# Attention layer on one core: division and lower halves on VectorE, small group-norm steps on GpSimd, a new order over key tiles

## The chip, the cores and the metric

One core of a Trainium2 chip runs the whole program, two layers one after the other, in one launch. The metric is the device time in microseconds (us) of one execution. The engines are PE (TensorE; PEld is its weight load), DVE (VectorE), ACT (ScalarE), POOL (GpSimd) and SP (SyncE, which only issues DMAs here).

## The reference, cut to what matters

Layer 0, the one that the change touches, for 16 images of 256 channels and 32 x 32 = 1024 pixels, 4 heads of 64 channels:

```
xn  = group_norm(x, 8 groups) * weight + bias
qkv = qkv_w @ xn + qkv_b                       # 768 x 1024 per image
a   = softmax(q^T k / 8)                       # 1024 x 1024 per head
o   = v a^T                                    # 64 x 1024 per head
out = x + p_w @ o + p_b
```

Layer 1 (depthwise convolution, linear attention in windows, two linear layers) reads layer 0's output from memory. All is in fp32. To have fp32's precision from matmuls, each operand is split into an upper half (rounded to a shorter format, names ending in _u) and a lower half (the rest, _l), and a product is three matmuls: upper by upper, upper by lower, lower by upper.

## The kernel before, in words

**Tiling.** All of layer 0 for one image stays in SBUF. For each image the engines walk through 4 heads h and, in each, 8 key tiles j of 128 keys; "tile (h, j)" below is one such step. Each engine has its own instruction stream, written out by the same loops (`image`, L440 and its like on each engine), and they meet by semaphores. The first and last image are written separately, images 1 to 14 are a hardware loop.

**A tile.** PE makes the scores of 128 keys by 1024 queries (`scores`, L367: four matmuls of 512 columns, stacked operands key1/qry1 and key2/qry2, which hold upper and lower halves one below the other). ACT takes the exponential out of PSUM (`probs`, L517: p_f), then rounds it (p_u). POOL computes the lower half p_l = p_f - p_u (`lower_probs`, L805). Two tiles later (LAG) PE weighs the values with them (`weigh`, L382: six matmuls into the accumulator av, of which the last two need p_l).

**The maxima of the next head.** While head h is being weighed, PE makes for head h+1 the scores the other way round, 128 queries by 1024 keys, eight times (`row_scores`, L342: two matmuls, below "a row product"), and DVE takes the maximum of each row out of PSUM (`row_max`). PE then turns the eight columns of maxima (`turn_max`), and DVE places them in qry2 (`place_max`). `MAX_AT` says at which tile j each of the eight row products stands. For head 3 the next head is head 0 of the next image.

**The other work, by tile.** `V_AT`: the value products and their split; the lower half v_lo on DVE. `QK_AT`: the query and key products of one pair of heads (12 matmuls each), copied by ACT (qk_u), lowered by DVE (qk_l), then stacked into key1, qry1, key2 and qry2 by DMAs that SP issues (`stack1`, four of 256 KB for a head, and `stack2`, two). `QK_AT[1]` is for heads 2 and 3 of this image, `QK_AT[0]` for heads 0 and 1 of the next. `STATS_AT`, `GROUP_AT`, `RSTD_AT`, `AFFINE_AT`: the statistics of the next image's group norm, on instructions of 128x2 elements. `NORM_AT`: ACT writes xn_u and xn_f, and the lower half xn_l follows. At j = 1 ACT takes the logarithm of the last head's sums out of av, at j = 2 DVE copies its result (`copy_out`), and every second head ACT makes the reciprocals (rec). Then o_n is divided by its sums (o_n times rec), rounded (o_u, DVE), lowered (o_l), and projected at `PROJ_AT`, which DVE adds to yt (`add_projection`); SP stores yt and loads the next image's input into it.

**PSUM slots.** All products but av share three PSUM slots in turn, in the order that `products0` lists. A product can start only when the third product before it has been read by its engine:

```
def __getitem__(self, name):
    turn, slot = divmod(self.at[name], len(self.slots))
    return Product(*self.slots[slot], turn, self.loops)
```

Every engine executes its stream in order, so an instruction that waits holds back all behind it. In `image` of PE, a tile is: scores, row products, turning, value products, weighing, and then qk products, group products, projections. Weighing at tile j = 0 of a head (which stands at (h, 2)) waits for `copy_out` and the logarithm, and in head 0 also for v_lo:

```
if needed(4 * b + h):
    pe.wait_ge(av_copied, 4 * b + h)
    pe.wait_ge(ln_ready, 4 * b + h)
```

The first row product of a head waits for its stacked copies:

```
if i == 0:
    pe.wait_ge(stacked1[h % HEADS0], 4 * DMA * (b + h // HEADS0 + 1))
```

Of the kernel before, what the change touches and what calls it, by code (L numbers as in the profile page):

```python
# [94 lines left out]
class Slots:  # L95
# [14 lines left out]
def layer0(nc, x, vectors, qkv_wT, p_wT, y):  # L110
    B, C, N = x.shape
# [14 lines left out]
    with ExitStack() as ctx:  # L126
# [171 lines left out]
        def _(pe):  # L298
# [57 lines left out]
            def turn_max(sl, h):  # L356

                for i in range(5, 8):
                    it = sl["max", h, i]
                    pe.wait_ge(it.free, it.filled)  # L360
# [260 lines left out]
        def _(dve):  # L621
# [74 lines left out]
            def group_spread(sl, images):  # L696

                n = GN_OPS * (images - 1)
# [4 lines left out]
                it = sl["group", False]  # L703
                dve.wait_ge(it.free, it.filled)
                gn(nc.vector.tensor_tensor(dev[:], mv[:, :, 0], gmean[:], ALU.subtract))
                dve.wait_ge(gn_made, n + 7)
                gn(nc.vector.tensor_tensor(newton[:], dev[:], dev[:], ALU.mult))
                dve.wait_ge(gn_made, n + 8)
                gn(nc.vector.tensor_tensor(spread[:], newton[:], mv[:, :, 1], ALU.add))
# [8 lines left out]

            def group_affine(images):

                n = GN_OPS * (images - 1)
                dve.wait_ge(rstd_ready, 2 * images)
                gn(nc.vector.tensor_tensor(newton[:], rstd[:], rstd[:], ALU.mult))
                dve.wait_ge(gn_made, n + 11)
                gn(nc.vector.tensor_tensor(dev[:], newton[:], gvar[:], ALU.mult))
                dve.wait_ge(gn_made, n + 12)
                gn(nc.vector.tensor_scalar(newton[:], dev[:], -0.5, 1.5, ALU.mult, ALU.add))
                dve.wait_ge(gn_made, n + 13)
                gn(nc.vector.tensor_tensor(dev[:], newton[:], rstd[:], ALU.mult))
                dve.wait_ge(gn_made, n + 14)  # L730
                gn(nc.vector.tensor_tensor(gn_a[:], dev[:], gnw, ALU.mult))
                dve.wait_ge(gn_made, n + 15)
                nc.vector.tensor_tensor(newton[:], gmean[:], gn_a[:], ALU.mult).then_inc(shift_made, 1)
                dve.wait_ge(shift_made, images)
                gn(nc.vector.tensor_tensor(gn_c[:], gnb, newton[:], ALU.subtract))

# [21 lines left out]
            def image(b, sl, first=False, last=False):  # L758
                for h in range(HEADS0):
                    for j in range(JT):  # L760
# [14 lines left out]
                        if not last:  # L775
                            if (h, j) == STATS_AT:
                                image_stats(b + 2)
                            if (h, j) == GROUP_AT[0]:
                                group_spread(sl, b + 2)
                            if (h, j) == GROUP_AT[1]:  # L780
                                group_var(sl, b + 2)
                            if (h, j) == AFFINE_AT:
                                group_affine(b + 2)
# [9 lines left out]
                        if j == OUT_AT and h % 2 == 0 and not (first and h == 0):  # L793
                            upper_out(2 * b + h // 2)
# [3 lines left out]
            upper_out(2 * B)  # L798
# [5 lines left out]
        def _(pool):  # L804
# [10 lines left out]
            def divide(pairs):  # L815

                pool.wait_ge(av_copied, 2 * pairs)
                pool.wait_ge(rec_ready, pairs)
                nc.gpsimd.tensor_tensor(o_n[:], o_n[:], rec[:], ALU.mult).then_inc(o_n_ready, 1)  # L820

            def lower_out(pairs):
                pool.wait_ge(o_u_ready, pairs)
                nc.gpsimd.tensor_tensor(o_l[:], o_n[:], o_u[:].bitcast(F32), ALU.subtract).then_inc(o_l_ready, 1)

            def lower_normed(images, t):

                n = CT * (images - 1) + t
                pool.wait_ge(xn_f_ready, n + 1)
                nc.gpsimd.tensor_tensor(xn_l[:, t, :], xn_f[:], xn_u[:, t, :].bitcast(F32),  # L830
                                        ALU.subtract).then_inc(xn_l_ready, 1)
# [21 lines left out]
            pool.sem_inc(consts_made, 1)  # L853
            const(nc.gpsimd.memset(v_on[:].bitcast(F32), 1.0))
            const(nc.gpsimd.memset(v_lo[:].bitcast(F32), 0.0))
            pool.sem_inc(v_ones, 1)
            lower_normed(1, 0)
            lower_normed(1, 1)
            pool.wait_ge(bias_made, 1)

            def image(b, sl, first=False, last=False):
                for h in range(HEADS0):
                    for j in range(JT):
                        lower_probs(b, sl, h, j)
                        if j == OUT_AT and h % 2 == 0 and not (first and h == 0):
                            divide(2 * b + h // 2)
                            lower_out(2 * b + h // 2)
# [787 lines left out]
```

## Time and profile before

| what | value |
|---|---|
| median of 3 runs | 3013.3 us (3012.98 to 3013.32) |
| the profiled execution | 3013.95 us |
| its span, first to last instruction | 3012.2 us |
| PE busy | 2654.4 us (88%) |
| PEld busy | 2111.9 us (70%) |
| DVE busy | 1916.4 us (64%) |
| ACT busy | 1937.8 us (64%) |
| POOL busy | 1856.7 us (62%) |
| mean granted TensorE clock | 0.955 |
| HBM traffic over the span | 29 GB/s |

A busy share is an average over both layers.
### The profile page before, as it was taken

To read this page: it belongs to the slowest core of one execution; us is meant where nothing else is said; L and a number is where in the kernel's file an instruction comes from. 1 tells how busy PE (TensorE), PEld (TensorE's weight loads), DVE (VectorE), ACT (ScalarE), POOL (GpSimd) and SP (SyncE) were. 2 spreads that over 40 slices of the span, in tenths; PEclk is the share of its full clock that TensorE was granted. 3 is DMA by queue.
4 is the path that set the end of the run, shared out by engine and by line. 5 is a ranking of instruction groups with operands and counts; after the bars stand their busy time and mean duration, and the time that the engine had idled before them with its cause. 6 is when DMAs were issued, how large, how long until landed. Compare 5 with 4: busy or idle time off the path is not lost. (4 is left out here: it accounts for less than half of the span.)

```text
span 3012.2 us, 36894 instructions
## 1 busy us (share of the span) xinstructions
PE 2654.4 (88%) x12136; PEld 2111.9 (70%) x12136; DVE 1916.4 (64%) x2013; ACT 1937.8 (64%) x2104; POOL 1856.7 (62%) x810
## 2 busy tenths in 40 slices
PE   4999999999999999999999999995698988989897
PEld 3777777777777777777777777774476777777676
DVE  3655646556465564655646556453788898888983
ACT  3666666666666666666666666663467677676764
POOL 2677677776777767777677776775235344453444
PEclk8999999999999999999999999997798989989899
DMA  3124222242222422224222242222010111101100
GB/s 98 43 65 111 70 63 70 64 110 70 63 70 65 109 70 63 70 60 114 70 63 70 61 112 70 49 70 83 15 43 29 42 42 42 42 28 42 42 29 29
DMA packets 56128, 189.35 MB, mean 63 GB/s; under 512 B 8083, under 2 KB 10390, under 8 KB 56086
## 3 DMA queue, kind: packets, MB, share of 16 engines
q1 hardware_dynamic: 56086, 188.80, 23.2%
q8 instruction: 25, 0.41, 0.1%
q14 instruction: 17, 0.14, 0.0%
HBM read 54.55 MB, written 33.55 MB: 29 GB/s over the span
## 5 line engine op out<-in xcount | busy, mean ns | idle before, releaser
L812 POOL TENSOR_TENSOR p_l<-p_f,p_u 128x1024 fp32r<-128x1024 f32 x512 | 1222.2, 2399 | 571.0 <-ACT p_u L531 568.8
L526 ACT ACTIVATE p_f<-slot 128x1024 f32<-128x1024 f32 x512 | 524.6, 1025 | 474.7 <-PE slot L379 471.4
L646 DVE TENSOR_REDUCE neg_max<-slot 128x1 f32<-128x1024 f32 x512 | 598.1, 1214 | 133.6 <-PE slot L352 132.9
L531 ACT CAST p_u<-p_f 128x1024 fp32r<-128x1024 f32 x512 | 537.6, 1050 | 16.2
L352 PE MATMUL slot<-key,qry 128*128 128x512 f32 x1024 | 315.7, 411 | 84.2 <-DVE yt L679 27.0
L398 PE MATMUL av<-p_l,v_on 128*128 128x512 f32 x1024 | 332.2, 406 | 43.4 <-POOL p_l L812 42.5
L377 PE MATMUL slot<-qry,key 128*128 128x512 f32 x1024 | 328.3, 402 | 14.8 <-DVEq L717 11.0
L393 PE MATMUL av<-p_u,v_on 128*128 128x512 f32 x1024 | 332.7, 406 | 5.2 <-DVE o_n L664 5.2
L1567 POOL TENSOR_SCALAR q_w<-q_w 128x1024 f32<-128x1024 f32 x32 | 88.4, 2765 | 403.0 <-ACT q_w L1247 403.0
L395 PE MATMUL av<-p_u,v_lo 128*128 128x512 f32 x1024 | 327.5, 401 | 0.0
L379 PE MATMUL slot<-qry,key 128*128 128x512 f32 x1024 | 321.9, 395 | 0.0
L352 PEld LDWEIGHTS slot<-key,qry 128*128 128x128 f32 x1024 | 183.4, 190 | 176.3 <-ACT p_f L526 39.0
L1373 DVE SCALAR_TENSOR_TENSOR conv<-y_pad,tap,conv 128x1024 f32<-128x1024 f32 x224 | 288.1, 1286 | 16.0 <-ACT conv L1212 11.2
L398 PEld LDWEIGHTS av<-p_l,v_on 128*128 128x128 f32 x1024 | 190.8, 191 | 110.1 <-POOL p_l L812 67.6
L377 PEld LDWEIGHTS slot<-qry,key 128*128 128x128 f32 x1024 | 191.8, 191 | 62.5 <-DVEq L717 11.6
L395 PEld LDWEIGHTS av<-p_u,v_lo 128*128 128x128 f32 x1024 | 195.7, 191 | 46.3
L379 PEld LDWEIGHTS slot<-qry,key 128*128 128x128 f32 x1024 | 194.7, 190 | 46.7
L393 PEld LDWEIGHTS av<-p_u,v_on 128*128 128x128 f32 x1024 | 183.6, 190 | 54.5 <-issue 10.1
L1144 PE MATMUL slot<-v,k_w 128*128 128x130 f32 x512 | 92.3, 347 | 117.5 <-ACT k_w L1281 117.5
L504 ACT ACTIVATE qk_u<-slot,vecs 128x1024 fp32r<-128x1024 f32 x64 | 71.4, 1116 | 170.2 <-PE slot L304 170.2
L664 DVE COPY o_n<-av 64x1024 f32<-64x1024 f32 x64 | 77.9, 1217 | 158.4 <-PE av L398 158.0
L1144 PEld LDWEIGHTS slot<-v,k_w 128*128 128x128 f32 x512 | 86.8, 257 | 120.9 <-ACT k_w L1281 119.6
(172 smaller groups left out, 5018.6 us busy)
## 6 DMA issues: line engine op xcount, KB each, us to landing
qry<-qk_u SPq DMA_DIRECT2D x128, 256.0 KB, 4.8
key<-qk_u SPq DMA_DIRECT2D x128, 256.0 KB, 4.7
xt<-in_x SPq DMA_DIRECT2D x16, 1024.0 KB, 7.0
yt<-in_x SPq DMA_DIRECT2D x16, 1024.0 KB, 4.9
key<-qk_l SPq DMA_DIRECT2D x64, 256.0 KB, 5.0
qry<-qk_l SPq DMA_DIRECT2D x64, 256.0 KB, 4.5
layer_out<-yt SPq DMA_DIRECT2D x16, 1024.0 KB, 4.8
y_in<-layer_out SPq DMA_DIRECT2D x16, 1024.0 KB, 4.9
```

Of the source, the lines that this page charges most:

```text
L352: mm = nc.tensor.matmul(out[:, n], qry1[:, h % HEADS0, i * P:(i + 1) * P], key1[:, h % HEADS0, n], start=True, stop=True)
L377: nc.tensor.matmul(out[:, n], key1[:, h, jj], qry1[:, h, n], start=True, stop=False)
L379: mm = nc.tensor.matmul(out[:, n], key2[:, s, jj], qry2[:, s, n], start=False, stop=True)
L393: nc.tensor.matmul(av[:, n], upper, p_u[:, r, n], start=(j == 0), stop=False)
L395: nc.tensor.matmul(av[:, n], lower, p_u[:, r, n], start=False, stop=False)
L398: mm = nc.tensor.matmul(av[:, n], upper, p_l[:, r, n], start=False, stop=(j == JT - 1))
L526: nc.scalar.activation(p_f[:, g % WHOLE_RING, :], src[:], ACT.Exp, scale=SCALE).then_inc(it.free, 1)
L531: nc.scalar.copy(p_u[:, g % RING, :], p_f[:, g % WHOLE_RING, :]).then_inc(p_u_ready, 1)
L646: nc.vector.tensor_reduce(neg_max[:, i:i + 1], src[:], AX.X, ALU.max, negate=True).then_inc(it.free, 1)
L812: nc.gpsimd.tensor_tensor(p_l[:, g % RING, :], p_f[:, g % WHOLE_RING, :], p_u[:, g % RING, :].bitcast(F32), ALU.subtract).then_inc(p_l_rea ...
L1144: mm = nc.tensor.matmul(o[:, at_:at_ + P + 2], k_w[:, n, t * P:(t + 1) * P], v, start=(i == 0), stop=(i == len(mine) - 1))
L1373: nc.vector.scalar_tensor_tensor(out=image_view(to), in0=y_pad[:, t, dy:dy + SIDE, dx:dx + SIDE], scalar=tap[:, t, 3 * dy + dx:3 * dy + dx ...
```

## The change

- The division (`divide`), o_l (now in `split_out`) and xn_l (`lower_normed`) go from POOL to DVE: six instructions of 128x1024 elements an image, as tensor_tensor with two SBUF inputs.
- `group_spread` and `group_affine` (ten instructions of 128x2) go from DVE to POOL; DVE keeps the copy of the mean and the variance.
- The row products stand at j = 0, 1, 2, 3, 3, 4, 4, 5 instead of 2, 2, 2, 3, 3, 4, 4, 5.
- qk products: (0, 2), (0, 4) instead of (0, 4), (0, 6), and (2, 4), (2, 5) instead of (2, 4), (2, 6).
- Group norm of the next image: statistics (0, 7) instead of (0, 3), group products (1, 1), (1, 3) instead of (0, 5), (0, 7), the affine step (1, 4) instead of (1, 1), normalising (1, 6) to (2, 1) instead of (1, 2) to (1, 5).
- Division (2, 7) and (0, 7), o_u and o_l (3, 0) and (1, 0), all at j = 5 of heads 2 and 0 before; projections at (3, 6), (3, 7), (1, 6), (1, 7) instead of (3, 0), (3, 1), (1, 0), (1, 1).
- `turn_max` waits for the newest maximum in each slot, which is the same for the new order.

```diff
-MAX_AT = (2, 2, 2, 3, 3, 4, 4, 5)
+MAX_AT = (0, 1, 2, 3, 3, 4, 4, 5)
 TURN_AT = 6
 V_AT = ((0, 0), (0, 1))
-QK_AT = {1: ((0, 4), (0, 6)), 0: ((2, 4), (2, 6))}
-STATS_AT, GROUP_AT, RSTD_AT, AFFINE_AT = (0, 3), ((0, 5), (0, 7)), (1, 0), (1, 1)
-NORM_AT = (((1, 2), (1, 3)), ((1, 4), (1, 5)))
-EMPTY_AT, RECIPROCAL_AT, OUT_AT = 1, 2, 5
-PROJ_AT = {1: ((3, 0), (3, 1)), 0: ((1, 0), (1, 1))}
+QK_AT = {1: ((0, 2), (0, 4)), 0: ((2, 4), (2, 5))}
+STATS_AT, GROUP_AT, RSTD_AT, AFFINE_AT = (0, 7), ((1, 1), (1, 3)), (1, 4), (1, 4)
+NORM_AT = (((1, 6), (1, 7)), ((2, 0), (2, 1)))
+LOWER_AT = ((2, 0), (2, 2))
+EMPTY_AT, RECIPROCAL_AT = 1, 2
+DIVIDE_AT, OUT_AT = {1: (2, 7), 0: (0, 7)}, {1: (3, 0), 0: (1, 0)}
+PROJ_AT = {1: ((3, 6), (3, 7)), 0: ((1, 6), (1, 7))}
...
         @block.vector
...
+            def divide(pairs):
+
+                dve.wait_ge(av_copied, 2 * pairs)
+                dve.wait_ge(rec_ready, pairs)
+                nc.vector.tensor_tensor(o_n[:], o_n[:], rec[:], ALU.mult).then_inc(o_n_ready, 1)
+
-            def upper_out(pairs):
+            def split_out(pairs):
                 dve.wait_ge(o_n_ready, pairs)
                 nc.vector.tensor_copy(o_u[:], o_n[:]).then_inc(o_u_ready, 1)
+                dve.wait_ge(o_u_ready, pairs)
+                nc.vector.tensor_tensor(o_l[:], o_n[:], o_u[:].bitcast(F32), ALU.subtract).then_inc(o_l_ready, 1)
+
+            def lower_normed(images, t):
+
+                n = CT * (images - 1) + t
+                dve.wait_ge(xn_f_ready, n + 1)
+                nc.vector.tensor_tensor(xn_l[:, t, :], xn_f[:], xn_u[:, t, :].bitcast(F32),
+                                        ALU.subtract).then_inc(xn_l_ready, 1)
...
-            def group_spread(sl, images):
+            def group_copy(sl):
...
+                            for t in range(CT):
+                                if (h, j) == LOWER_AT[t]:
+                                    lower_normed(b + 2, t)
...
+                        for pair in range(2):
+                            if not (first and pair == 0):
+                                if (h, j) == DIVIDE_AT[pair]:
+                                    divide(2 * b + pair)
+                                if (h, j) == OUT_AT[pair]:
+                                    split_out(2 * b + pair)
...
         @block.gpsimd
...
-            def divide(pairs):
...
-            def lower_out(pairs):
...
-            def lower_normed(images, t):
...
+            def group_spread(sl, images):
+
+                n = GN_OPS * (images - 1)
+                it = sl["group", False]
+                pool.wait_ge(it.free, it.filled)
+                nc.gpsimd.tensor_tensor(dev[:], mv[:, :, 0], gmean[:], ALU.subtract).then_inc(gn_made, 1)
...
+            def group_affine(images):
+
+                n = GN_OPS * (images - 1)
+                pool.wait_ge(rstd_ready, 2 * images)
+                nc.gpsimd.tensor_tensor(newton[:], rstd[:], rstd[:], ALU.mult).then_inc(gn_made, 1)
...
                         lower_probs(b, sl, h, j)
-                        if j == OUT_AT and h % 2 == 0 and not (first and h == 0):
-                            divide(2 * b + h // 2)
-                            lower_out(2 * b + h // 2)
-                        for t in range(CT):
-                            if NORM_AT[t][1] == (h, j) and not last:
-                                lower_normed(b + 2, t)
+                        if not last:
+                            if (h, j) == GROUP_AT[0]:
+                                group_spread(sl, b + 2)
+                            if (h, j) == AFFINE_AT:
+                                group_affine(b + 2)
```

## Rows read from the trace of the kernel before

**Rows 1.** Busy time by stretches of one image: us, busy of each engine, clock, DMA share.

```profile
400.00:525.60 125.60, 117.18 (x512) 91.18 (x510) 71.48 (x71) 82.81 (x83) 90.48 (x38) 0.99 0.29 75
```

**Rows 2.** The waits of PE in one image: us in total, times, longest.

```profile
PE av L398 <- POOL p_l L812: 2.8, 2, 1.6
PE slot L352 <- DVE yt L679: 1.9, 1, 1.9
PE slot L352 <- ACT p_f L526: 1.1, 1, 1.1
PE slot L352 <- DVE v_lo L638: 1.0, 1, 1.0
PE slot L377 <- DVEq L717: 0.8, 1, 0.8
PE slot L352 <- DVE neg_max L646: 0.7, 2, 0.4
```

**Rows 3.** Timeline of PE: two following tiles without further products.

```profile
499.62 0.63 PE L377 MATMUL slot<-qry,key 128*128 128x512 f32 x2
...
501.93 0.63 PE L377 MATMUL slot<-qry,key 128*128 128x512 f32 x2
```

**Rows 4.** Timeline of PE behind the longest wait of an image.

```profile
483.68 1.20 PE L352 MATMUL slot<-key,qry 128*128 128x512 f32 x4 [1.93 <-DVE yt L679]
...
488.85 1.07 PE L352 MATMUL slot<-key,qry 128*128 128x512 f32 x4
```

**Rows 5.** Two microseconds of that stretch: busy of each engine, clock.

```profile
485.00:487.00 2.00, 2.00 (x6) 1.58 (x7) 2.00 (x3) 0.00 (x0) 0.98 (x1) 0.59 0.99 350
```

**Rows 6.** Timeline of PE, tiles (0, 1) to (0, 2).

```profile
443.93 0.63 PE L393 MATMUL av<-p_u,v_on 128*128 128x512 f32 x2
...
449.25 0.65 PE L393 MATMUL av<-p_u,v_on 128*128 128x512 f32 x2
```

**Rows 7.** Groups of instructions by line, to 2140 us: busy us, mean ns, idle before.

```profile
L812 POOL TENSOR_TENSOR p_l<-p_f,p_u 128x1024 fp32r<-128x1024 f32 x512 | 1222.2, 2399 | 571.0 <-ACT p_u L531 568.8
...
L664 DVE COPY o_n<-av 64x1024 f32<-64x1024 f32 x64 | 77.9, 1217 | 158.4 <-PE av L398 158.0
...
L668 DVE CAST o_u<-o_n 128x1024 fp32r<-128x1024 f32 x32 | 22.1, 691 | 79.2 <-POOL o_n L820 79.2
```

**Rows 8.** Timeline of POOL, then of DVE, in the same 5 us.

```profile
464.02 2.41 POOL L812 TENSOR_TENSOR p_l<-p_f,p_u 128x1024 fp32r<-128x1024 f32 x1 [3.64 <-ACT p_u L531]
...
466.38 2.41 POOL L820 TENSOR_TENSOR o_n<-o_n,rec 128x1024 f32<-128x1024 f32 x1
...
464.49 1.95 DVE L705 TENSOR_TENSOR dev<-mv,gmean 128x2 f32<-128x2 f32 x1
...
466.48 2.33 DVE L707 TENSOR_TENSOR newton<-dev 128x2 f32<-128x2 f32 x1
```

**Rows 9.** Timeline of DVE and of POOL near 2955 us (layer 1).

```profile
2954.45 2.56 DVE L1424 TENSOR_TENSOR k_w<-k_in,knw 128x2304 f32<-128x2304 f32 x1
...
2955.26 3.98 POOL L1573 TENSOR_TENSOR q_w<-q_f,q_w 128x1024 f32<-128x1024 f32 x1
```

**Rows 10.** Timeline of POOL before the first image: a small instruction.

```profile
1.86 0.31 POOL L847 TENSOR_SCALAR_AFFINE_SELECT group_mean<-group_mean 128x128 f32<-128x128 f32 x1
```

**Rows 11.** Timeline: PE's first matmul behind a qk product, and DVE's work on it.

```profile
460.63 0.62 PE L377 MATMUL slot<-qry,key 128*128 128x512 f32 x2
...
461.98 1.28 DVE L628 SCALAR_TENSOR_TENSOR qk_l<-slot,vecs,qk_u 128x1024 fp32r<-128x1024 f32 x1 [2.11 <-ACT qk_u L504]
```

**Rows 12.** Timeline of PE before the first image: last qk matmul, first row product.

```profile
37.35 0.40 PE L304 MATMUL slot<-xn_u,qkv_l 128*128 128x512 f32 x1
...
47.23 5.53 PE L352 MATMUL slot<-key,qry 128*128 128x512 f32 x12 [9.48 <-DMA key<-qk_l]
```

**Rows 13.** Timeline of PE in the first image, tile (1, 2).

```profile
107.79 1.22 PE L393 MATMUL av<-p_u,v_on 128*128 128x512 f32 x2 [3.59 <-DVE o_n L664]
...
113.65 0.63 PE L393 MATMUL av<-p_u,v_on 128*128 128x512 f32 x2
```

More of the change, by code:

```diff
@@ L103, in __init__, with slot_of @@
         self.at = {name: before + k for k, name in enumerate(order)}
+    def slot_of(self, *name):
+        return self.at[name] % len(self.slots)
     def __getitem__(self, name):
@@ L356, in turn_max @@
             def turn_max(sl, h):
-                for i in range(5, 8):
-                    it = sl["max", h, i]
+                newest = {sl.slot_of("max", h, i): sl["max", h, i] for i in range(JT)}
+                newest.pop(sl.slot_of("maxT", h), None)
+                for it in newest.values():
                     pe.wait_ge(it.free, it.filled)
@@ L702, in group_spread @@
                 nc.vector.tensor_copy(gmean[:], src[:, 0:CT]).then_inc(it.free, 1)
[L703 to L709, printed above, removed]
             def group_var(sl, images):
@@ L717, in group_var @@
                 dve.sem_inc(it.free, 1)
[L719 to L735, printed above, removed]
             dve.wait_ge(weights_in, 3 * DMA)
@@ L746, in _ @@
             image_stats(1)
-            group_spread(head_slots, 1)
+            group_copy(head_slots)
             group_var(head_slots, 1)
-            group_affine(1)
+            lower_normed(1, 0)
+            lower_normed(1, 1)
             lower_qk(head_slots, 1, 0, 0)
@@ L826, in lower_normed @@
-            def lower_normed(images, t):
[L828 to L831, printed above, removed]
+            def group_spread(sl, images):
[3 more added lines that the diff above has]
+                nc.gpsimd.tensor_tensor(dev[:], mv[:, :, 0], gmean[:], ALU.subtract).then_inc(gn_made, 1)
+                pool.wait_ge(gn_made, n + 7)
+                nc.gpsimd.tensor_tensor(newton[:], dev[:], dev[:], ALU.mult).then_inc(gn_made, 1)
+                pool.wait_ge(gn_made, n + 8)
+                nc.gpsimd.tensor_tensor(spread[:], newton[:], mv[:, :, 1], ALU.add).then_inc(gn_made, 1)
@@ new lines, in group_affine @@
+            def group_affine(images):
+                n = GN_OPS * (images - 1)
+                pool.wait_ge(rstd_ready, 2 * images)
+                nc.gpsimd.tensor_tensor(newton[:], rstd[:], rstd[:], ALU.mult).then_inc(gn_made, 1)
+                pool.wait_ge(gn_made, n + 11)
+                nc.gpsimd.tensor_tensor(dev[:], newton[:], gvar[:], ALU.mult).then_inc(gn_made, 1)
+                pool.wait_ge(gn_made, n + 12)
+                pool.sem_inc(waited, 1)
+                nc.gpsimd.tensor_scalar(newton[:], dev[:], -0.5, 1.5, ALU.mult, ALU.add).then_inc(gn_made, 1)
+                pool.wait_ge(gn_made, n + 13)
+                nc.gpsimd.tensor_tensor(dev[:], newton[:], rstd[:], ALU.mult).then_inc(gn_made, 1)
+                pool.wait_ge(gn_made, n + 14)
+                nc.gpsimd.tensor_tensor(gn_a[:], dev[:], gnw, ALU.mult).then_inc(gn_made, 1)
+                pool.wait_ge(gn_made, n + 15)
+                nc.gpsimd.tensor_tensor(newton[:], gmean[:], gn_a[:], ALU.mult).then_inc(shift_made, 1)
+                pool.wait_ge(shift_made, images)
+                nc.gpsimd.tensor_tensor(gn_c[:], gnb, newton[:], ALU.subtract).then_inc(gn_made, 1)
@@ L853, in _ @@
             pool.sem_inc(consts_made, 1)
+            group_spread(head_slots, 1)
+            group_affine(1)
             const(nc.gpsimd.memset(v_on[:].bitcast(F32), 1.0))
@@ L856, in _ @@
             pool.sem_inc(v_ones, 1)
-            lower_normed(1, 0)
-            lower_normed(1, 1)
             pool.wait_ge(bias_made, 1)
```

17 lines of the change are left out of this document (3 added, 14 removed).

## The prediction

> **What bounds the kernel now.** The page comes first: layer 0 takes some 2080 of 3012 us with PE as its busiest engine, and layer 1 isn't touched. The busy time by stretches of one image shows what a steady image costs: 125.6 us, the same to 0.1 us in seven stretches of it, with PE busy for 117.2 and POOL, ACT and DVE each for less than 91 [rows 1]. So PE sets the pace, and the change can give only what PE waits for. The waits of PE in one image name it: p_l 2.8, the addition to yt 1.9, p_f 1.1, v_lo 1.0, gvar 0.8 and neg_max 0.7, in sum 8.3 us [rows 2]. By their places in the timeline they lie at tiles (3, 0) and (2, 0) for p_l, (1, 2) for yt, (2, 2) for p_f, (0, 2) for v_lo and (1, 0) for gvar.
>
> The timeline of PE gives the pace: a tile that is only ten matmuls of 512 columns lasts 2.31 us, 0.233 each [rows 3]. Hence a row product for a maximum (two matmuls) is 0.47, a projection (six) 1.4, a qk product (twelve) 2.8, the turning of the maxima 0.12.
>
> One more item hides in busy time. Behind the 1.9 us wait, 14 matmuls take 5.17 us instead of 3.26 [rows 4], and the clock there is 0.59, between 2.4 and 1.2 GHz [rows 5]: 1.9 us. At (0, 2) PE needs 5.32 us for sixteen matmuls, 3.73 at its pace, so 1.6 in waits where the list has 1.0 [rows 6]. An image is thus 8.3 + 0.6 + 1.9 = 10.8 us of loss and 114.8 of work. 10.8 is what the new losses must stay below.
>
> **What the change removes.** Six POOL instructions of 2.4 us an image (two divisions, two o_l, two xn_l) leave POOL, 14.4 of its 90.5 us [rows 1, 7]; p_l is alone there, but for ten tiny steps. On DVE those steps cost far more than their size: a 128x2 instruction took 1.95 and the next 2.33 us, each ending within 0.03 us of the end of the POOL instruction beside it (466.43 and 468.79), the second of these queued behind the first [rows 8]. This is a lock. It works the other way too: a POOL instruction that started while DVE read two SBUF inputs took 3.98 us instead of 2.4 [rows 9].
>
> Row by row of the list: the p_l waits go, as nothing precedes p_l but small steps; gvar goes, as DVE loses its locked steps; yt goes with its 1.9 us of clock, for the projections now lie at tiles 6 and 7, with no row product directly behind the first and no group_affine ahead of the addition on DVE; p_f and neg_max go, as one row product stands at each of tiles 0, 1, 2 instead of three at tile 2. POOL's small steps have no row of their size; the nearest, a 128x128 one, took 0.31 [rows 10], the other end is a p_l's 2.4 [rows 7]. I take 0.3: seven of them behind p_l of (1, 4) are 2.1 us, in front of tiles that last 2.8 to 3.9 us against p_l's 2.4, so free. Two waits come to POOL: group_spread for DVE's mean at (1, 1), with p_l of (1, 2) queued behind it and wanted at (1, 4) only, and group_affine for ACT's rstd, ready by then. The only thing left is the loss at (0, 2).
>
> **What it adds**, tile by tile on PE, each a wait for a slot (the third product before) or a flag:
> (0, 0): the row product takes the slot of the second projection, 0.93 us of scores behind it; its addition takes 1.3 (as long as qk_l, the same form [rows 11]), and starts and flags take 0.3: 0.65.
> (0, 2): weighing waits for copy_out, queued on DVE behind v_lo. From the end of the v product to weighing it is 5.3 us now [rows 6]. The work between shrinks from sixteen matmuls to twelve: 2.5 lost instead of 1.6.
> (0, 3): the second row product takes the slot of the qk product of (0, 2). qk_l is ready 2.6 us behind such a product (460.63 to 463.26 [rows 11]), PE arrives after 1.4: 1.3.
> (1, 0) and (3, 0): head products start at tile 0, so the copies key1 and qry1 must have landed by then. Before the first image this path stands bare: last qk matmul handed over by 37.58, row product at 47.23, so 9.65 us for ACT, DVE, SP's four issues and landing [rows 12]. The qk product ends at (0, 4); PE has 2.8 + 2.45 + 2.33 + 0.93 = 8.5 us of work: 1.1 lost. The other ends at (2, 5), with 2.45 + 2.33 + 0.93 = 5.7: **3.9 lost**. Before, it ended at (2, 6) and was wanted at (3, 2), with 12 us of work between. On SP nothing else is in the way: stack2 of head 3 is gone by (2, 1), the store and load of yt, now 6 tiles later, by (2, 3).
> (1, 2): POOL and DVE meet. The division gets through in (0, 7). In (1, 0) DVE does the maximum, o_u (0.7 [rows 7]) and then o_l, which waits for o_u's flag; p_l is queued and takes its 2.4 us first, as in [rows 8]. Then o_l (1.2, as 2304 columns take 2.56 [rows 9]), the maximum of (1, 1), the mean and copy_out (1.2 [rows 7]) follow. PE wants copy_out 1.4 us behind the last weighing of the head. The queue ends 2.1 us too late. If the lock cost nothing, 0.4.
> Here a rule of the Trainium skill is weighed. The two rows show the lock with instructions of two SBUF inputs; of the cast o_u, with one, they show nothing. "SBUF — State Buffer", section "SBUF: two separate sides", says that the pair of ports is held exclusively for a whole instruction, also by a one-input VectorE instruction in a two-port mode. By that o_u holds p_l back as well and the wait is 2.8, some 10 us over all images; the sum stands without it.
> (3, 2) has the same chain, but its row product comes 3.9 us late and POOL is idle by then: 0.2, covered by the slower clock.
> (2, 0) to (2, 3): ACT has two normalisations, a logarithm and a reciprocal in three tiles, its second xn_f also waits for DVE's first xn_l, and the xn_l steps meet p_l once: 0.4, between 0 and 1.1, p_f's wait now. (2, 7): slot of the qk product, 0.25.
> Idle in sum: 0.65 + 2.5 + 1.3 + 1.1 + 2.1 + 0.4 + 0.25 + 3.9 = 12.2.
> Clock: behind a 3.59 us wait, 14 matmuls took 5.86 us, 2.6 too many [rows 13]; behind 1.9 us, 1.9 [rows 4], and the image's mean of 0.99 [rows 1] leaves none for its shorter waits. So 2.6 at (3, 0), 1.9 at (0, 2) and nothing at (1, 2) are 4.5; the bounds are 0 and 6.4, with 1.9 at (1, 2) too.
>
> **The sum.** 12.2 + 4.5 = 16.7 against 10.8: 5.9 us an image. It holds for 14 images; the first has waits of its own now (3.59 among them) that make up for the new ones, the last has no products for a next. 83 us more. At the tail the division and o_l are 1.2 each instead of 2.4, 2.4 us less, and 1.5 less ahead of the first image: 4 in all. The profiled execution took 3013.95 us (span 3012.2, 1.75 around it), 0.65 over the median of 3013.3. So 3013.95 + 79 = **3093 us**, 2.6% slower.
>
> **Rivals.** A measurement of this kernel tells 0.2%, 6 us, from no change.
> The lock is cheap (0.13): a big DVE instruction gets its turn at once and only tiny ones lose theirs. Then (1, 2) loses 0.4: 24 us less, 3069. Against it: [rows 8, 9].
> The lock is dear (0.08): p_l wins also ahead of o_u. 2.4 more at (1, 2) and 1.9 of clock, 14 times: 60 more, 3153.
> The spread doesn't do what it is said to (0.07): p_f and neg_max stay at their 1.8 us: 25 more, 3118.
> Faster (0.14): waits swallow one another. Each wait of PE lets ACT, DVE and POOL catch up, so that one counts per head: 2.5, 1.1, 0.4, 3.9, with 1.9 of clock: 9.8, one below 10.8, and with the 4 us 2996. It decides from a loss of 10.7 down. For it: the engines beside PE have 35 us and more to spare [rows 1]. Against it: (0, 3), (1, 0) and (3, 0) count from the end of a qk product, which moves with PE. A rule points the same way: the "GPSIMD Engine Reference", section "When to use GPSIMD", sends elementwise work on two inputs to VectorE, as GpSimd is about twice as slow; [rows 7, 9] agree (2.4 against 1.2). Where POOL is what PE waits for this gives the 2.8 us of [rows 2], and no more.
> No change (0.06): the copies land some 2 us sooner than in [rows 12], and the lock is cheap: about 3014.
>
> **How the numbers follow.** The forecast has 0.52. Slower: 0.52 + 0.13 + 0.08 + 0.07 = 0.80, of which I move 0.01 to no change: slower 0.79, same 0.07, faster 0.14. The range takes in no change, the cheap lock, the spread that fails and the clock's bounds, 3005 to 3140; outside are the faster case and half of the dear lock.
>
> **What would show it.** In the profile after: a wait of row products for key or qry at (3, 0) of near 3.9 us and at (1, 0) of near 1.1; weighing that waits for o_n at (0, 2) and (1, 2); a row product that waits for qk_l at (0, 3); slower clock behind (3, 0); no p_l, gvar or yt of 1.9; o_l on DVE of up to 3.6 us where p_l lies beside it; an image of some 131.5 us. If PE doesn't wait for DMA at (3, 0), the main step is wrong. If images are shorter than 125.6, waits have swallowed each other.

## The result, and the profile after

The kernel after the change takes 3063.3 us (median of 4 runs, 3058.7 to 3068.5), the kernel before 3013.3 beside it: a ratio of 1.0166, 95% interval 1.0148 to 1.0184, so 50 us slower. The forecast was 79 us slower, 3093 us; the range from 3005 to 3140 held the time. The profiled execution took 3063.68 us (span 3061.8, mean granted clock 0.949).

The busy time of one image, and of three short stretches in it and in the next (us, busy of PE, PEld, DVE, ACT, POOL, granted clock, DMA share, GB/s), answers to [rows 1, 5]:

```profile
519.70:649.40 129.70, 118.38 (x517) 92.94 (x518) 76.44 (x68) 84.32 (x84) 82.06 (x43) 0.99 0.30 76
546.00:548.00 2.00, 1.71 (x5) 1.37 (x6) 0.71 (x1) 0.00 (x0) 1.90 (x1) 0.65 1.01 223
588.00:592.00 4.00, 3.38 (x15) 2.77 (x16) 1.71 (x2) 2.06 (x3) 2.40 (x1) 1.00 0.09 19
718.00:722.00 4.00, 4.00 (x13) 3.13 (x13) 0.13 (x1) 0.48 (x1) 2.05 (x1) 0.66 0.00 0
```

An image lasts 129.7 us, as the statistics of the first image that has them and those thirteen images later (222.9 and 1909.2 us) also give, instead of 125.6. 4.1 us in 14 images are 57 us; the ends give 7 back. No engine beside PE has become the bound: ACT, the busiest of them, has 84 of 129.7 us.

The waits of PE in that image, which answer to [rows 2] (us in total, times, longest; one of the three for rec, of 0.6, ended just ahead of the window):

```profile
PE slot L357 <- DMA key<-qk_l: 4.6, 2, 3.6
PE av L399 <- DVE o_n L670: 2.4, 1, 2.4
PE av L399 <- ACT rec L545: 1.5, 3, 0.6
PE slot L357 <- DVE neg_max L652: 1.1, 1, 1.1
PE slot L357 <- DVE qk_l L634: 1.1, 1, 1.1
PE av L399 <- ACT p_u L537: 0.5, 1, 0.5
PE slot L357 <- DVE yt L697: 0.4, 1, 0.4
...
```

None of the six waits of [rows 2] with its old releaser and place is left (p_l, gvar and v_lo are gone, yt is down from 1.9 to 0.4), and others of more weight stand there. The timeline of PE has them by place, at (3, 0), (0, 2), (1, 0), (1, 2), and once more (0, 2), one image later:

```profile
546.29 0.97 PE L357 MATMUL slot<-key,qry 128*128 128x512 f32 x2 [3.58 <-DMA key<-qk_l]
...
550.27 0.63 PE L385 MATMUL slot<-qry,key 128*128 128x512 f32 x2
...
588.62 0.72 PE L399 MATMUL av<-p_u,v_on 128*128 128x512 f32 x2 [2.39 <-DVE o_n L670]
...
613.41 0.73 PE L357 MATMUL slot<-key,qry 128*128 128x512 f32 x2 [1.00 <-DMA key<-qk_l]
...
620.61 0.73 PE L357 MATMUL slot<-key,qry 128*128 128x512 f32 x2 [1.13 <-DVE neg_max L652]
621.88 0.72 PE L399 MATMUL av<-p_u,v_on 128*128 128x512 f32 x2 [0.53 <-ACT p_u L537]
...
717.00 1.00 PE L399 MATMUL av<-p_u,v_on 128*128 128x512 f32 x2 [2.39 <-DVE o_n L670]
```

Behind the 3.58 us wait the first ten matmuls take 3.98 us (546.29 to 550.27) instead of 2.33, at a granted clock of 0.65, between 2.4 and 1.2 GHz: 1.65 us. Behind the 2.39 us wait the clock stayed at 1.00 in this image and was 0.66 in the next, after the same wait.

The last place is where the two engines meet. DVE, then POOL, in the same 12 us:

```profile
611.80 1.46 DVE L676 TENSOR_TENSOR o_n<-o_n,rec 128x1024 f32<-128x1024 f32 x1
...
615.32 0.75 DVE L680 CAST o_u<-o_n 128x1024 fp32r<-128x1024 f32 x1
616.11 3.31 DVE L682 TENSOR_TENSOR o_l<-o_n,o_u 128x1024 fp32r<-128x1024 f32 x1
619.34 1.21 DVE L652 TENSOR_REDUCE neg_max<-slot 128x1 f32<-128x1024 f32 x1
...
620.54 1.20 DVE L670 COPY o_n<-av 64x1024 f32<-64x1024 f32 x1
...
612.38 5.95 POOL L813 TENSOR_TENSOR p_l<-p_f,p_u 128x1024 fp32r<-128x1024 f32 x2 [0.20 <-ACT p_u L537]
618.76 2.87 POOL L813 TENSOR_TENSOR p_l<-p_f,p_u 128x1024 fp32r<-128x1024 f32 x1 [0.43 <-ACT p_u L537]
```

o_l, ready to start at 616.11, ends at 619.42, 1.1 us behind the end of POOL's pair of p_l at 618.33: of its 3.31 us some 2.1 were waiting, and the row maximum and copy_out behind it on DVE with it. The other way round, p_l of 618.76 takes 2.87 instead of 2.40. POOL's small steps take some 0.19 us each.

### The profile page after: what moved, and what is told of

Read it like the earlier page. It is cut to its first block and busy times, and to the rows that moved or that the text cites. A ratio compares the mean times of both kernels' runs of the same rounds, so it can differ in the third digit from the quotient of the medians.

```text
span 3061.8 us, 36846 instructions
## 1 busy us (share of the span) xinstructions
PE 2667.3 (87%) x12136; PEld 2133.2 (70%) x12136; DVE 1982.3 (65%) x1949; ACT 1935.1 (63%) x2104; POOL 1702.3 (56%) x874
## 5 line engine op out<-in xcount | busy, mean ns | idle before, releaser
L813 POOL TENSOR_TENSOR p_l<-p_f,p_u 128x1024 fp32r<-128x1024 f32 x512 | 1264.6, 2475 | 787.2 <-ACT p_u L537 786.8
L652 DVE TENSOR_REDUCE neg_max<-slot 128x1 f32<-128x1024 f32 x512 | 613.6, 1220 | 326.9 <-PE slot L357 325.4
L399 PE MATMUL av<-p_u,v_on 128*128 128x512 f32 x1024 | 340.1, 414 | 60.0 <-DVE o_n L670 40.6
L383 PE MATMUL slot<-qry,key 128*128 128x512 f32 x1024 | 334.8, 409 | 5.1 <-DVE qk_l L634 2.8
L357 PEld LDWEIGHTS slot<-key,qry 128*128 128x128 f32 x1024 | 189.8, 192 | 197.9 <-DMA key<-qk_l 95.2
L385 PE MATMUL slot<-qry,key 128*128 128x512 f32 x1024 | 325.1, 399 | 0.0
L634 DVE SCALAR_TENSOR_TENSOR qk_l<-slot,vecs,qk_u 128x1024 fp32r<-128x1024 f32 x64 | 82.2, 1284 | 250.7 <-ACT qk_u L510 250.7
L404 PEld LDWEIGHTS av<-p_l,v_on 128*128 128x128 f32 x1024 | 199.0, 195 | 50.8 <-POOL p_l L813 1.5
```

Of the source, the lines that this page charges most:

```text
L357: mm = nc.tensor.matmul(out[:, n], qry1[:, h % HEADS0, i * P:(i + 1) * P], key1[:, h % HEADS0, n], start=True, stop=True)
L383: nc.tensor.matmul(out[:, n], key1[:, h, jj], qry1[:, h, n], start=True, stop=False)
L385: mm = nc.tensor.matmul(out[:, n], key2[:, s, jj], qry2[:, s, n], start=False, stop=True)
L399: nc.tensor.matmul(av[:, n], upper, p_u[:, r, n], start=(j == 0), stop=False)
L404: mm = nc.tensor.matmul(av[:, n], upper, p_l[:, r, n], start=False, stop=(j == JT - 1))
L652: nc.vector.tensor_reduce(neg_max[:, i:i + 1], src[:], AX.X, ALU.max, negate=True).then_inc(it.free, 1)
```

## The experiments

The theory held at first was the prediction's: what costs is PE's wait for the copies of the qk products at (3, 0), so its removal gives the 50 us back. Its rival: the port of SBUF that DVE and POOL share, and so the steps moved to DVE, cost the time. In the expectations A is each time the theory held then and B its rival; C is the one formed after early_copies, two causes that hide each other. Times are to be read beside 3063 for after and 3013 for before; each ratio is to the kernel before, on the same chip. Diffs are against the kernel after where nothing else is said.

**late3.** Head 3's row products back where they were:

```diff
-MAX_AT = (0, 1, 2, 3, 3, 4, 4, 5)
+MAX_AT = ((0, 1, 2, 3, 3, 4, 4, 5),
+          (0, 1, 2, 3, 3, 4, 4, 5),
+          (0, 1, 2, 3, 3, 4, 4, 5),
+          (2, 2, 2, 3, 3, 4, 4, 5))
...
```

> The changed kernel, with the row products of head 3 alone back at tiles 2, 2, 2, 3, 3, 4, 4, 5. Theory A (the transfers into key1 and qry1 are late for head 3's first row product): the wait for key at (3, 0), 3.6 to 3.8 us an image, and most of the slow clock behind it, 1.7 us, go; some 0.7 us of waits for neg_max and p_f come back at (3, 2) and (3, 3). 4.7 us less an image, 15 images: about 2993 us, under the kernel before. Theory B (the port that DVE and POOL share is what costs): nothing in this touches it, about 3063 us.

3014.0 us, ratio 0.9998 (0.9988 to 1.0007): 49 us gained, and no change left to before. So the place of these products is decisive. But it is 21 us short of what the first theory asks: in the waits from 130 to 2130 us, DMA fell from 69.6 us to 15.7, while o_n rose from 40.6 (21 times) to 53.3 (38 times).

**qk_late.** The second qk product for the next image one tile later, where it was before:

```diff
-QK_AT = {1: ((0, 2), (0, 4)), 0: ((2, 4), (2, 5))}
+QK_AT = {1: ((0, 2), (0, 4)), 0: ((2, 4), (2, 6))}
```

> The changed kernel, with the second query/key product for the next image at (2, 6) instead of (2, 5). Theory A: the product ends 2.45 us later (the length of tile (2, 6)) against head 3's first row product, so the wait for key at (3, 0) grows from 3.7 to 6.1 us, 37 us more in 15 images: about 3100 us. Theory B: as before that edit, 3063 us within 6.

3113.9 us, 1.0333 (1.0311 to 1.0354): 50.6 us more, 3.6 an image. The waits for DMA rise from 69.6 to 112.5 us, the longest from 3.8 to 6.5, that is 2.7 for a product that ends some 2.45 later. So the end of that product sets (3, 0) in this direction. The whole is 14 us more than expected, and what the rest beside the waits for DMA is was not told apart. In the other direction the time doesn't follow:

**early_copies.** SyncE issues each of the four copies as soon as its source is ready, the two of qry first:

```diff
-                for dst, src in ((qry1[top, h, :], qk_u[rows, 0, :]), (key1[top, h, :], qk_u[rows, 1, :]),
-                                 (qry1[low, h, :], qk_u[rows, 0, :]), (key1[low, h, :], qk_l[rows, 1, :])):
+                for n, (dst, src) in enumerate(((qry1[top, h, :], qk_u[rows, 0, :]), (qry1[low, h, :], qk_u[rows, 0, :]),
+                                                (key1[top, h, :], qk_u[rows, 1, :]), (key1[low, h, :], qk_l[rows, 1, :]))):
+                    if products is not None:
+                        if n in (0, 2):
+                            sp.wait_ge(qk_u_ready, 2 * (2 * b + h // 2 + 1 - 1) + n // 2 + 1)
...
+                        if n == 3:
+                            for it in products:
+                                sp.wait_ge(it.free, it.filled)
```

> The changed kernel, with SP's four copies for the first head of a pair issued as soon as each source is there: the two of qry1 behind qk_u's query half, one of key1 behind its key half, the last behind qk_l. The same work at the same tiles, only the path from the qk product to the row product is shorter. Theory A: the last copy starts 1.8 us sooner and has fewer beside it, so the wait for key falls from 3.7 to between 0.5 and 2 us at (3, 0) and from 1.0 to 0 at (1, 0), and some of the 1.7 us of slow clock goes: 2985 to 3010 us. Theory B (the copies are hidden, the steps moved to DVE cost the time): 3063 us.

3064.3 us, 1.017 (1.0153 to 1.0187): nothing gained, with not one wait for DMA left. The theory of the copies as the whole cause falls. The waits of PE from 130 to 2130 us and the stretch around (3, 2), DVE, POOL, PE:

```profile
PE av L395 <- DVE o_n L666: 93.8, 46, 3.2
PE slot L353 <- DVE neg_max L648: 33.8, 14, 2.4
```

```profile
537.15 2.97 DVE L672 TENSOR_TENSOR o_n<-o_n,rec 128x1024 f32<-128x1024 f32 x1
...
541.18 1.76 DVE L676 CAST o_u<-o_n 128x1024 fp32r<-128x1024 f32 x1
542.98 3.32 DVE L678 TENSOR_TENSOR o_l<-o_n,o_u 128x1024 fp32r<-128x1024 f32 x1
546.22 1.21 DVE L648 TENSOR_REDUCE neg_max<-slot 128x1 f32<-128x1024 f32 x1
547.35 1.20 DVE L666 COPY o_n<-av 64x1024 f32<-64x1024 f32 x1
...
539.50 11.34 POOL L809 TENSOR_TENSOR p_l<-p_f,p_u 128x1024 fp32r<-128x1024 f32 x4 [0.46 <-ACT p_u L533]
...
548.69 0.73 PE L395 MATMUL av<-p_u,v_on 128*128 128x512 f32 x2 [3.21 <-DVE o_n L666]
```

PE no longer stands still at (3, 0), so ACT keeps bringing exponentials, and POOL has four p_l in a row. The division, o_u and o_l each meet one (2.97, 1.76 and 3.32 us instead of 1.2, 0.7 and 1.2), the maxima and copy_out queue behind them, and PE waits 3.21 us at (3, 2). In the kernel after, at the same place, the division met a p_l too (2.97 us), but then PE stood still, and POOL was idle from 547.90 to 553.19, which is when o_u and o_l ran, at full pace. POOL, then DVE:

```profile
542.76 5.14 POOL L813 TENSOR_TENSOR p_l<-p_f,p_u 128x1024 fp32r<-128x1024 f32 x2 [0.46 <-ACT p_u L537]
553.19 2.40 POOL L813 TENSOR_TENSOR p_l<-p_f,p_u 128x1024 fp32r<-128x1024 f32 x1 [5.30 <-ACT p_u L537]
...
548.43 0.68 DVE L680 CAST o_u<-o_n 128x1024 fp32r<-128x1024 f32 x1
549.15 1.23 DVE L682 TENSOR_TENSOR o_l<-o_n,o_u 128x1024 fp32r<-128x1024 f32 x1
```

So the 3.6 us wait had emptied POOL's queue, and that was the chain's cover.

**short_pl** and **early_short** test that: p_l shortened, so that the port is held for less, without and with the early copies. The rest of p_l stays at the zero that it is set to once, so these two kernels leave out the lower half of three quarters of the probabilities. They are the last two cells of a table of two by two.

```diff
-    nc.gpsimd.tensor_tensor(p_l[:, g % RING, :], p_f[:, g % WHOLE_RING, :], p_u[:, g % RING, :].bitcast(F32),
+    c = slice(0, 256)
+    nc.gpsimd.tensor_tensor(p_l[:, g % RING, c], p_f[:, g % WHOLE_RING, c], p_u[:, g % RING, c].bitcast(F32),
...
```

> The changed kernel, with POOL's p_l computed for the first 256 of 1024 columns and zero in the rest: the weighing leaves out the lower half of the other probabilities. PE never waits for p_l in the changed kernel's trace, so this takes away nothing but POOL's time on the port, 2.4 us a tile down to some 0.7. Theory C (two causes, each hiding the other: the copies for the next head, and DVE's chain o_n, o_u, o_l waiting for p_l on the port): only the late copy_out and maximum at (1, 2) go, 1.7 us an image, as at (3, 0) the copies are late whatever POOL does: 3030 to 3045 us. Theory A (the copies alone): the same. Theory B (the port alone): 2980 us or less.

> Both edits together: early_copies (alone 3064 us, no gain) and the short p_l (leaves out the lower half of three quarters of the probabilities). Theory C: neither cause hides the other now, and the 3.7 us at (3, 0), the 1.0 at (1, 0), the 3.4 at (3, 2), the 2.6 and 0.8 at (1, 2) and the slow clock behind them are all gone, 7 us or more of an image: 2930 to 2965 us. If early_copies gained nothing for another reason (the copies themselves, SP), this is no faster than short_pl.

| | copies as changed | early copies |
|---|---|---|
| p_l whole | 3063.3 | 3064.3 |
| p_l short | 3039.0, 1.0091 (1.0064 to 1.0118) | 2936.3, 0.9742 (0.9722 to 0.9761) |

One remedy gives 24 us, the other nothing, both together 127 (the clock that comes back with the waits included: its mean is 0.949 in after, 0.948 and 0.942 with one remedy, 0.958 with both). Theory B asked for 2980 us or less of the short p_l alone, and falls too; C's ranges held both. With the short p_l alone PE still waits for DMA; with both, no wait for DMA or neg_max is left, and that for o_n is half of the 93.8 us of early_copies:

```profile
PE slot L357 <- DMA key<-qk_l: 70.1, 30, 3.8
```

```profile
PE av L395 <- DVE o_n L666: 48.8, 46, 2.4
```

The chain is what changed: the division, o_u and o_l take 2.14, 1.76 and 3.25 us on average in early_copies, and 1.26, 0.70 and 1.71 in early_short. So there are two causes, and the chain hides the worth of the early copies altogether: nothing with the chain in place, 103 us without it. The short p_l is worth 24 us with the late copies and 128 with the early ones. It also relieves POOL itself (26 us busy an image instead of 82), but PE waited for no p_l in after, nor in early_copies.

**pool_back.** Division, o_l and xn_l back to POOL, at the change's tiles:

```diff
-                nc.vector.tensor_tensor(o_n[:], o_n[:], rec[:], ALU.mult).then_inc(o_n_ready, 1)
...
+                nc.gpsimd.tensor_tensor(o_n[:], o_n[:], rec[:], ALU.mult).then_inc(o_n_ready, 1)
...
+                            if not (first and pair == 0):
+                                if (h, j) == DIVIDE_AT[pair]:
+                                    divide(2 * b + pair)
+                                if (h, j) == OUT_AT[pair]:
+                                    lower_out(2 * b + pair)
```

> The changed kernel, with the division, o_l and xn_l back on POOL at the tiles where the change has them on DVE. Theory A: p_l waits come back, 1 to 1.6 us at three places, while the 1.9 us at (1, 2) shrink; the waits for key stay: 3063 to 3090 us. Theory B: the big instructions no longer meet on the port, about 3015 us.

3128.9 us, 1.0374 (1.0357 to 1.0392), 65.6 us slower than after, and beyond what either theory had. At these tiles the move to VectorE is itself a gain. Of this kernel, from 200 to 2140 us, the line of the cast that stayed on DVE:

```profile
L674 DVE CAST o_u<-o_n 128x1024 fp32r<-128x1024 f32 x29 | 64.7, 2233 | 25.6 <-POOL o_n L797 25.6
```

It stands behind p_l in nearly every execution: 2.23 us on average instead of 0.69 [rows 7], and then o_l has 2.4 to do on POOL.

**stt.** The same three operations as scalar_tensor_tensor with a scalar of 1.0, another form of two-input instruction:

```diff
-                nc.vector.tensor_tensor(o_n[:], o_n[:], rec[:], ALU.mult).then_inc(o_n_ready, 1)
+                nc.vector.scalar_tensor_tensor(out=o_n[:], in0=o_n[:], scalar=1.0, in1=rec[:], op0=ALU.mult,
+                                               op1=ALU.mult).then_inc(o_n_ready, 1)
...
```

> The changed kernel, with the division, o_l and xn_l on DVE as scalar_tensor_tensor (times 1.0) instead of tensor_tensor; the same numbers come out. In layer 1 such an instruction with two SBUF inputs, conv at 1.29 us, is never longer beside POOL. Theory A: o_l at (1, 0) falls from 3.3 to 1.3 us, copy_out at (1, 2) is no longer late, 1.7 us less an image at most: 3038 to 3063 us, and the waits for key stay. Theory B: most of the 50 us goes, about 3015 us. If the form makes no difference to the port, the durations stay and so does the time.

3066.7 us, 1.0167 (1.0148 to 1.0185): no difference, and o_l takes 3.31 us at the same place. The form isn't what makes the lock. The convolution that the expectation takes as its example was misread: its operand and result conv lie in PSUM, so it has one input in SBUF and not two.

**small_back.** The ten small group-norm steps back on DVE, at the change's tiles:

```diff
+                gn(nc.vector.tensor_tensor(dev[:], mv[:, :, 0], gmean[:], ALU.subtract))
...
+                gn(nc.vector.tensor_tensor(newton[:], rstd[:], rstd[:], ALU.mult))
...
-                nc.gpsimd.tensor_tensor(dev[:], mv[:, :, 0], gmean[:], ALU.subtract).then_inc(gn_made, 1)
...
-                nc.gpsimd.tensor_tensor(newton[:], rstd[:], rstd[:], ALU.mult).then_inc(gn_made, 1)
```

> The changed kernel, with the small group-norm steps back on DVE, at the tiles of the change. Theory A with the lock: two of three steps at (1, 1) and two to four of seven at (1, 4) wait for a p_l each, some 2 us apiece; copy_out at (1, 2) is 4 us later, and weighing with it, and row maxima behind (1, 4) are late: 4 to 6 us more an image, 3120 to 3155 us. If DVE's spare time covers them: 3063 us.

3175.3 us, 1.054 (1.0522 to 1.0558): 112 us slower than after, 20 more than the upper end expected. The cost was underestimated, as its steps show (DVE, POOL, then PE):

```profile
662.70 1.94 DVE L744 TENSOR_TENSOR newton<-rstd 128x2 f32<-128x2 f32 x1
...
665.65 2.20 DVE L756 TENSOR_TENSOR gn_c<-vecs,newton 128x2 f32<-128x2 f32 x1
...
662.22 2.39 POOL L843 TENSOR_TENSOR p_l<-p_f,p_u 128x1024 fp32r<-128x1024 f32 x1 [1.44 <-ACT p_u L537]
665.48 2.36 POOL L843 TENSOR_TENSOR p_l<-p_f,p_u 128x1024 fp32r<-128x1024 f32 x1 [0.86 <-ACT p_u L537]
...
669.09 0.27 PE L371 MATMUL slot<-ident,neg_max 128*8 128x128 f32 x1 [3.13 <-issue]
```

Of seven steps two meet a p_l, the first and the last, and end with it (664.64 and 667.85); the five between them take 0.16 or 0.17 us each. The last row maximum starts behind them, and turning the maxima waits 3.13 us for it. Waits of this kind sum to 44.2 us from 130 to 2130 us, and those for o_n rise from 40.6 to 65.3.

**max_old.** All heads' row products as before, the rest of the change kept (`MAX_AT` (2, 2, 2, 3, 3, 4, 4, 5) for every head).

> The changed kernel, with the row products of all heads back at tiles 2, 2, 2, 3, 3, 4, 4, 5. Theory A: no wait for key is left, the late copy_out at (1, 2) is covered by three row products, but each head has its waits for p_f and neg_max at tiles 2 and 3, 1 to 3 us with the clock: within 1% of late3's 3014 us, 3000 to 3040. If the spread is a gain in itself in heads 0 to 2, this is the slower of the two; if it is a loss everywhere, it is under 3000.

3037.2 us, 1.008 (1.0064 to 1.0097), near the upper end: 26 us better than after. The waits for DMA are gone, and PE waits for p_f instead (61.3 us, 31 times, up to 3.1) and for gmean (22.6, 14 times). Against late3, the spread in heads 0 to 2 is worth 23 us.

**best1** was an attempt to mend the change: `MAX_AT` (0, 1, 2, 3, 4, 4, 5, 5), (1, 2, 2, 3, 3, 4, 4, 5), the change's own and (2, 2, 3, 3, 4, 4, 5, 5) for heads 0 to 3, and at (0, 1) and (0, 2) the logarithm issued ahead of ACT's copy of the value rows, and copy_out ahead of v_lo, with PE waiting for the second half of the values only at the weighing that uses it.

> The changed kernel, with each wait that the trace of it shows given its room: head 3's row products at 2, 2, 3, 3, 4, 4, 5, 5 and head 1's at 1, 2, 2, 3, 3, 4, 4, 5 (copies land first, no queue behind o_l), head 0's at 0, 1, 2, 3, 4, 4, 5, 5 (no slot of a qk product taken too soon), and at (0, 1) and (0, 2) the logarithm ahead of the second half of the values on ACT, copy_out ahead of it on DVE, and PE waiting for that half only where it uses it. Theory A: 3.7 + 1.0 + 1.7 + 2.4 + 1.1 us of waits and 1.7 to 3.4 us of clock go, some 11 us of 15 an image: about 2900 us, 2860 to 2950. Theory B: about 3050.

3009.5 us, 0.9986 (0.9977 to 0.9996), 110 us short of what I held and within 0.2% of the kernel before. The hand-over at (0, 2) was won, and the chain took it: the three steps in succession, 9.1 us where 3.1 is their work, beside a POOL that works through.

```profile
526.05 2.98 DVE L680 TENSOR_TENSOR o_n<-o_n,rec 128x1024 f32<-128x1024 f32 x1
529.06 2.78 DVE L684 CAST o_u<-o_n 128x1024 fp32r<-128x1024 f32 x1
531.88 3.31 DVE L686 TENSOR_TENSOR o_l<-o_n,o_u 128x1024 fp32r<-128x1024 f32 x1
...
528.40 11.34 POOL L818 TENSOR_TENSOR p_l<-p_f,p_u 128x1024 fp32r<-128x1024 f32 x4 [0.45 <-ACT p_u L541]
```

**small_alone.** The kernel before with one part of the change, the small steps on POOL at their old tiles (diff against the kernel before):

```diff
-                gn(nc.vector.tensor_tensor(dev[:], mv[:, :, 0], gmean[:], ALU.subtract))
...
-                gn(nc.vector.tensor_tensor(newton[:], rstd[:], rstd[:], ALU.mult))
...
+                nc.gpsimd.tensor_tensor(dev[:], mv[:, :, 0], gmean[:], ALU.subtract).then_inc(gn_made, 1)
...
+                nc.gpsimd.tensor_tensor(newton[:], rstd[:], rstd[:], ALU.mult).then_inc(gn_made, 1)
```

> The kernel before, with the small group-norm steps alone on POOL; the division, o_l and xn_l stay on POOL, and every tile is as before. The wait for yt at (1, 2), 1.9 us with 1.9 us of slow clock, and the one for gvar, 0.8 us, came from DVE's locked steps and go; POOL's ten steps of 0.2 us and their waits lengthen the p_l waits by less than 0.5 us: 4 us less an image, about 2950 us, 2935 to 2970. If the addition to yt was late for another reason: 3013 us.

2976.8 us, 0.9868 (0.9849 to 0.9886): 37 us faster than before, 86 faster than the change, and 7 above the range expected. The 1.9 us wait for yt is gone, and an image lasts 123.2 us. One detail missed: the wait of PE for gvar, which the prediction and the expectation put down to DVE's locked steps, stays with 1.0 us a time. gvar is short (0.15 us); it queues behind qk_l and the placing of the maxima.

**best2** takes up what was left then: the kernel before's engines (o_u on DVE, where the expectation says ACT), small steps on POOL, early copies, the hand-over of best1, `MAX_AT` (1, 2, 3, 3, 4, 4, 5, 5) for head 0 and (1, 2, 2, 3, 3, 4, 4, 5) for the rest, and the division, o_u and o_l one tile earlier.

> The kernel before (division, o_l and xn_l on POOL, o_u's copy on ACT) with the small group-norm steps on POOL, and with the waits that were still left with that part alone (9.6 us of lost TensorE time per image, of which p_l and p_f 55 us, v_lo 15, gvar 14 and neg_max 13 over 2000 us) taken on: head 0's row products at key tiles 1,2,3,3,4,4,5,5 and those of the other heads at 1,2,2,3,3,4,4,5, the hand-over of the value rows between tiles (0,1) and (0,2), SyncE's copies issued as each source comes ready, and the division, o_u and o_l one key tile earlier. Theory P (the losses left are late products and a late lower half of p, which spreading mends, and on POOL the division stands in nobody's way): losses of 4 to 6 us per image instead of 9.6, that is 2900 us (2870 to 2925). Rival Q (POOL's long instructions, put ahead by a key tile, now stand on the shared port when p_l wants it, so that the wait for p_l only moves): 2965 to 3000 us. A gain beyond 2876 is expected by neither.

2926.3 us, 0.9703 (0.9686 to 0.972), 26 above the first theory's number and 1 above its range; the rival's is not reached. It beats both kernels: 87 us faster than before, 137 faster than the change. An image lasts 119.9 us. The waits of PE from 130 to 2130 us:

```profile
PE av L403 <- POOL p_l L791: 23.2, 16, 1.6
...
PE slot L356 <- DVE qk_l L634: 18.4, 15, 1.2
PE av L398 <- DVE o_n L670: 15.4, 31, 1.6
```

p_l was 38.1 in small_alone, p_f 17.3 and gvar 14.3, both gone; the waits for qk_l and o_n are new and take up part of it, which the forecast of this run had not counted. The four edits ran together; what each gives wasn't told apart.

## Why the prediction came out as it did

Direction and places were right. The size was 29 us too large: 1.8 us an image (16.7 us of loss forecast, 129.7 - 114.8 = 14.9 measured), which makes 25, and 3 to 4 at the ends (7 given back instead of 4).

| step | forecast, us | measured, us |
|---|---|---|
| (3, 0), copies | 3.9 | 3.58 |
| (0, 2), copy_out | 2.5 | 2.39 |
| (1, 2), the lock | 2.1 | 1.13 + 0.53 |
| (0, 3), qk_l | 1.3 | 1.13 |
| (1, 0), copies | 1.1 | 1.00 |
| (0, 0), yt | 0.65 | 0.45 |
| (2, 0) to (2, 3) | 0.4 | 0.61 |
| (2, 7) and (3, 2) | 0.25 | 0.18 + 0.26 |
| sum of idle | 12.2 | 11.3 |
| clock and the rest | 4.5 | 3.6 |

- **(3, 0) and (1, 0).** Mechanism and price as put, from the bare path of [rows 12]. But the reading that this wait is the change's main cost, with everything else at its own price, failed: early_copies removed it and gained nothing. What this reading passed over stands in the step for (3, 2), "its row product comes 3.9 us late and POOL is idle by then: 0.2". The cover was named and the 0.2 is right beside 0.26 measured, but what it covers was not priced: without it the same place waits 3.21 us. The sum held, since it was made for the kernel in which the cover exists.
- **(1, 2).** The lock is there as [rows 8] had it (o_l 3.31 of up to 3.6 forecast). The term was 0.4 too large: o_u slipped in between two p_l in 0.75 us, and o_l had 2.1 us of p_l to wait out instead of 2.4. The price of the lock, 24 us in the rival without it, is what short_pl gave.
- **The clock.** The term was over by 0.9. I took 2.6 at (3, 0) from [rows 13]; 1.65 was measured there. At (0, 2) I took 1.9; it was nothing in one image and slower in the next.
- **The removals.** p_l, p_f, neg_max at its old place and the 1.9 us of yt went. gvar went in the change, but small_alone shows that taking the locked steps off DVE, the reason given, does not remove it.
- **POOL's small steps** at 0.19 us instead of 0.3 changed nothing.
- **The rivals.** The measured 3063 lies nearer to the 3069 of the cheap lock than to the forecast, and that is coincidence: this rival has 0.4 us at (1, 2), where 1.66 were measured, and o_l at full speed. "Waits swallow one another" was argued from slack on the engines. It is wrong for the places named (each counted) and right in a way not seen: not PE's waits of after, but the wait at (3, 0) and one that would have come.
- **The rules.** A cast with one SBUF input stands behind p_l: o_u took 1.76 us in early_copies, 2.78 in best1 and 2.23 on average in pool_back, against 0.69 [rows 7]. The Trainium skill's "SBUF — State Buffer", section "SBUF: two separate sides", says this of a one-input VectorE instruction in a two-port mode, and these rows agree. The 2.8 us at (1, 2) worked out from it didn't come (1.66 measured): this one o_u passed between two p_l in 0.75 us. The Trainium skill's "GPSIMD Engine Reference", section "When to use GPSIMD", sends elementwise work on two inputs to VectorE; pool_back agrees for the 128x1024 instructions (66 us lost by taking them back at the change's tiles), while best2, the fastest kernel, has them on POOL, where PE doesn't wait for them.

## What to carry to other kernels

Before a wait is called the cost of a change, ask what it gives time to: a wait can be the only reason why the next chain is short, and only an experiment with both removed tells the two prices (here 0, 24 and 127 us). A short instruction on the engine that shares a port with long ones can cost nearly as much as the long one (1.94 to 2.20 us for a step of 0.16), so the ten 128x2 steps were worth more to move than the six of 128x1024: at the change's tiles, taking them back costs 112 us, and the six 66. The ten alone, moved in the kernel before, give 37. Work that is spread to earlier tiles must be held against the landing of its inputs, head by head.

## What the runs showed of the hardware

A DVE instruction and one of POOL's two-input instructions, both with their inputs in SBUF, took turns whole: where POOL had four p_l in a row, each of three dependent DVE instructions found the next p_l started in the gap between them (2.98, 2.78 and 3.31 us), and paid most of its 2.4. DVE's row maxima and copies out of PSUM kept their 1.2 us beside p_l throughout.

Not all instructions are held, as layer 1 of the kernel after shows. DVE, then POOL:

```profile
2736.04 0.23 DVE L1427 TENSOR_TENSOR knw<-knw,krn 128x72 f32<-128x72 f32 x1
2736.31 0.65 DVE L1429 TENSOR_SCALAR knw<-knw 128x72 f32<-128x72 f32 x1
2736.99 2.32 DVE L1431 TENSOR_TENSOR knw<-knw,krn 128x72 f32<-128x72 f32 x1
...
2744.52 6.58 DVE L1383 SCALAR_TENSOR_TENSOR conv<-y_pad,tap,conv 128x1024 f32<-128x1024 f32 x5
...
2734.14 2.77 POOL L1577 TENSOR_SCALAR q_w<-q_w 128x1024 f32<-128x1024 f32 x1 [0.54 <-ACT q_w L1257]
2736.87 2.35 POOL L1583 TENSOR_TENSOR q_w<-q_f,q_w 128x1024 f32<-128x1024 f32 x1
2743.55 4.68 POOL L1589 TENSOR_TENSOR x<-x1wb,x 128x1024 f32<-128x1024 f32 x2 [4.32 <-DVE x L1468]
```

Five steps of the convolution run beside POOL's two-input instructions, both at full pace (1.3 and 2.35 us each). Their operand conv lies in PSUM, so each has one input in SBUF. The three steps on knw are all of 128x72 elements in SBUF. Beside POOL's two-input instruction, the one with two inputs takes 2.32 us and ends with it, to 0.1 us. Beside POOL's instruction of one input, a like step takes its 0.23 us in the midst of it, while the step with one input, 0.20 us at its shortest, takes 0.65 and ends with it. So who is held depends on both instructions: two inputs of DVE stood behind POOL's two and passed beside POOL's one. A second case agrees: v_cut<-v,cut_mask, two SBUF inputs and 1.50 us in all 16 executions, ran from 2731.85 inside POOL's one-input instruction of 2730.84 to 2733.61. No run tested it by changing either instruction.

Why the same 2.39 us wait of PE is followed by a granted clock of 1.00 in one image and 0.66 in the next stays open.
